# Weight splits in small pieces, first inputs with landings of their own, later inputs loaded by ScalarE's queue

## The chip, the cores and the metric

The kernel runs on one core of a Trainium2 chip. The core has five engines with instruction streams of their own: TensorE (PE, with its weight loads PEld), VectorE (DVE), ScalarE (ACT), GpSimd (POOL) and SyncE (SP), which issues transfers. The metric is device time in microseconds. Before the change the median of three runs was 930.46 us (929.79 to 933.54).

## The reference

Sixteen images of 256 tokens with 192 channels go through a tower of five blocks, all in float32:

```
h = L0_tok(x)                     # windowed attention, 12 heads, queries max-pooled: 256 -> 128 tokens
h = h + L0_attn(layernorm(h))     # random-feature attention, projection, residual, layer norm
h = h + L0_ffn(layernorm(h))      # one of 3 experts per image, 192 -> 768 -> 192, GELU
h = h + L1_attn(layernorm(h))     # selective scan over the tokens, 16 states per channel
h = h + L1_ffn(layernorm(h))      # 192 -> 128 -> 192, output product, layer norm
```

All matrix products of the large weights are done in float16 parts: a weight is kept as a high part (its float16 rounding) and a low part (the remainder), and so is the other operand. This is why each weight must be split once, after it has landed and before its first product. x is split in the same way for every image.

## The kernel before, in words

The 16 images are worked on in G = 4 groups of GB = 4. Each group passes three threads: attention (the token attention, image by image), middle (random-feature attention and experts, the group at once) and scan (the selective scan and the last feed-forward block). program() runs G + 2 = 6 stages; in stage s the attention of group s, the middle of group s - 1 and the scan of group s - 2 stand beside each other. So stage 0 holds one thread, stage 1 two, stages 2 and 3 three.

Each engine has its own generator for each thread, and each generator yields between its turns. program() gives each turn a position between 0 and 1 from the tables T_TIMES, M_TIMES and S_TIMES and the spans beside them, sorts all turns of a stage by position and emits them in that order. There is no dynamic scheduling: the order of instructions on an engine is fixed, and an instruction waits on semaphores, with all behind it.

An image's attention has seven turns (T_TIMES has 3 for each). On VectorE these are: less_max for three banks of scores (reduce_max at L1326 and the difference at L1330), transposed_lo (L1311) with query_max between, values_lo (L1306), and the division by the row sums (L1364, L1370). ScalarE's turns have the exponentials (L625), the transposed copies (L629), and the evacuations of queries, keys (L604, L601) and values (L613) for the next image. TensorE has scores (L888, L890), transposes (L900), the projections of the next image (L818 to L822) and the weighted values (L914 to L916). GpSimd has the query masks (queries(), L445 and L448) and the split of an input (split_x(), L435 to L438), and in the scan the weights and the sums of products (L540, L533).

The weights come in NCH = 10 chunks through two halves of `stage`, which lies in the scan's memory. Chunks 0 and 1 are the attentions' weights (576 and 1152 columns), 2 to 4 the three experts (768), 5 to 9 the scan's (1280). load_chunk(c) on SyncE waits until chunk c - 2 is wholly split, and issues the load. split_chunk(c) on ScalarE writes the high parts (L583, L584, for experts also L588 and L590); split_chunk(c) on VectorE waits for all of them and writes the low parts (L1253, L1254, L1258). The setup thread has one turn for a whole chunk: chunks 1 to 6 in stage 0, 7 to 9 in stage 1, with positions from 0.12 to 1 on both engines. Chunks 1 to 4 must be split before the middle of group 0 uses them, all of them before its last product.

x is loaded by SyncE, image after image, into the one buffer x_raw (load_x(), L339), each when the image before has been split, and in the queue's order among the chunks and stores. GpSimd splits image b + 2 of a group at the start of image b's turns; image 0 of the next group at the end of the stage, image 1 at the start of the next.

Of the kernel before, what the change touches and what calls it, by code (L numbers as in the profile page):

```python
# [41 lines left out]
E, F = 3, 768  # L42
# [3 lines left out]
GB = 4  # L46
# [38 lines left out]
def tower(nc, x_t, w_att0, w_att1, w_exp, b_exp, w_scan, tproj_in, tbq_in, tbv_in, rows_in, rf_in, wg_in, w2_in, b2_in,  # L85
          a_in, dbias_in, fw1_in, fw2_in, fwo_in, fb_in, out):
    ctx = ExitStack()
    with ctx:
# [128 lines left out]
        x_in = signal("x_in", 16 * GB)  # L217
# [49 lines left out]
        SETUP_SPAN = (0.12, 1)  # L267
        T_SPAN, M_SPAN, S_SPAN = (0, 0.97), (0, 1), (0, 0.99)
        S_TIMES = 2 * NT * [1.3] + [3, 4, 2, 3, 4, 4, 3, 2, 3]
        SETUP = (range(1, 7), range(7, NCH))  # L270
# [5 lines left out]
        def program(attention, middle, scan, setup=None):  # L276

            for s in range(G + 2):
# [7 lines left out]
                if setup and s < 2:  # L286
                    threads.append((setup(s), len(SETUP[s]) * [1], SETUP_SPAN))
# [9 lines left out]
        for c in range(NCH):  # L297
            landed[c % 2] += 16 * (3 if 2 <= c < 2 + E else 1)
            D_STAGE.append(landed[c % 2])

# [16 lines left out]
        def _(e):  # L317
# [24 lines left out]
            load_x(0, 0)  # L342
# [11 lines left out]
            load_chunk(1)  # L354
            e.dma_start(featrow[0:64, :], rf_in[:, :]).then_inc(d_small, 16)
# [5 lines left out]
            load_x(0, 1)  # L361
            load_chunk(2)
            load_chunk(3)
            load_x(0, 2)
# [18 lines left out]
            for s in range(1, G):  # L383
                for b in range(2, GB):
                    if s > 1:
                        load_x(s, b)
                for b in range(2):
                    if s + 1 < G:
                        load_x(s + 1, b)
                if s >= 2:  # L390
                    store(s - 2)
            store(G - 2)
            store(G - 1)
# [4 lines left out]
        def _(e):  # L398
# [28 lines left out]
            def split_x(g, b):  # L427

                n = b % 2
                wait(e, x_in, g, 16 * (b + 1))  # L430
# [4 lines left out]
                e.tensor_copy(tx_h[:, n, :, :], x_raw[:, :, :]).then_inc(x_hi.sem, 1)  # L435
# [28 lines left out]
            def attention(g):  # L464
                if g == 0:
                    split_x(g, 0)
                split_x(g, 1)
# [16 lines left out]
                if g + 1 < G:  # L484
# [1147 lines left out]
```

## Time and profile before

| | |
|---|---|
| median of 3 runs | 930.46 us |
| profiled execution | 933.17 us |
| its span | 931.4 us |
| granted TensorE clock, mean | 0.881 |
| busy: PE, DVE, POOL, ACT | 74%, 69%, 46%, 42% |
| chain that ended last | PE 43%, DVE 34%, issue 9%, ACT 9%, POOL 4%, DMA 1% |

The page of the profile gives the busy time of each engine, the chain of work that ended last, and the costliest groups of instructions. "Idle before" is the time in which an engine had nothing to run ahead of an instruction, with what released it. By the times of VectorE's instructions the stages end at about 120, 268, 463, 652, 818 and 931 us. The busy shares are means over stages of different kinds: stage 0 has one thread, stages 4 and 5 lack the attention. So the rows below are taken from stages 0 and 1, where the setup thread runs, and two from stage 2.

### The profile page before, as it was taken

What the parts mean: (1) busy time and instruction counts of PE and PEld (TensorE: products, weight loads), DVE (VectorE), ACT (ScalarE), POOL (GpSimd) and SP (SyncE); (2) the same over time, 40 slices, a digit from 0 to 9 for tenths busy, and PEclk for the clock granted to TensorE, in tenths of its full rate; (3) what the DMA queues carried; (4) which work ended last, traced back from release to release, by engine and by line L of the source; (5) the groups of instructions that cost most, each with busy time, mean ns of one, the idle gap of its engine ahead of it and who ended that gap; (6) DMA issues with size and microseconds to landing.
All of it is one profiled execution on the core that took longest, in us unless ns stands there. A gap on an engine that the chain in (4) does not pass through costs nothing.

```text
span 931.4 us, 12672 instructions
## 1 busy us (share of the span) xinstructions
PE 692.9 (74%) x4458; PEld 463.2 (50%) x4458; DVE 640.7 (69%) x1068; ACT 387.3 (42%) x644; POOL 430.9 (46%) x480
## 2 busy tenths in 40 slices
PE   3764578958769997789589997797599858657743
PEld 2553455947625674458345763484257427322222
DVE  3456644465458678985677779957785894479983
ACT  2263436235555643444546443533563332253410
POOL 4021223021236773741376656612557563279961
PEclk9876779878879999999889997999899878889985
DMA  5133211000000000000000000000000000000000
GB/s 155 46 123 116 83 62 68 12 1 1 12 12 12 1 12 2 1 2 1 28 25 1 1 2 0 1 2 1 18 1 1 1 0 2 1 17 1 0 1 17
DMA packets 8877, 19.59 MB, mean 21 GB/s; under 512 B 1992, under 2 KB 4712, under 8 KB 8048
## 3 DMA queue, kind: packets, MB, share of 16 engines
q1 hardware_dynamic: 8816, 18.78, 6.0%
q8 instruction: 38, 0.62, 0.3%
q14 instruction: 23, 0.19, 0.1%
HBM read 17.20 MB, written 1.57 MB: 20 GB/s over the span
## 4 chain that ended last, share of the span: by engine, by line
PE 43%; DVE 34%; issue 9%; ACT 9%; POOL 4%; DMA 1%; DVEq 0%; POOLq 0%; SPq 0%; ACTq 0%
DVE scan_arena L1510 9%; DVE scan_arena L1501 5%; PE ps L818 4%; PE ps L822 4%; PE ps L821 4%; PE ps L820 4%; PE ps L819 4%; PE ps L1103 4%; PE ps L1055 3%; PE ps L1031 2%; PE ps L1044 2%; PE ps L1019 2%; DVE scan_arena L1517 2%; POOL ln_rs L457 2%; DVE ln_st L1264 2%
## 5 line engine op out<-in xcount | busy, mean ns | idle before, releaser
L540 POOL TENSOR_TENSOR scan_arena<-scan_arena,s_x 128x512 f32<-128x512 f32 x96 | 153.3, 1597 | 102.1 <-ACT scan_arena L753 102.1
L1510 DVE TENSOR_TENSOR_SCAN scan_arena<-scan_arena 128x512 f32<-128x512 f32 x96 | 168.4, 1754 | 3.3
L818 PE MATMUL ps<-x_h,sw_h 128*128 128x512 f16 x200 | 84.0, 420 | 105.6 <-DVE scan_arena L1517 53.5
L533 POOL TENSOR_TENSOR scan_arena<-scan_arena 128x512 f32<-128x512 f32 x88 | 128.2, 1457 | 23.4 <-DVE scan_arena L1517 23.3
L744 ACT ACTIVATE scan_arena<-s_dt,a_all 128x512 f32<-128x512 f32 x96 | 68.4, 716 | 74.8 <-DVE scan_arena L1510 74.7
L818 PEld LDWEIGHTS ps<-x_h,sw_h 128*128 128x128 f16 x200 | 20.8, 104 | 152.3 <-DVE scan_arena L1517 75.9
L819 PE MATMUL ps<-x_l,sw_h 128*128 128x512 f16 x200 | 82.8, 414 | 0.0
L1501 DVE SCALAR_TENSOR_TENSOR scan_arena<-ps,ra_all,scan_arena 128x512 f32<-128x512 f32 x96 | 71.0, 740 | 16.8 <-POOL scan_arena L540 14.2
L820 PE MATMUL ps<-x_h,sw_l 128*128 128x512 f16 x200 | 82.4, 412 | 0.0
L821 PE MATMUL ps<-x_d,sw_d 128*128 128x512 f16 x200 | 82.4, 412 | 0.0
L822 PE MATMUL ps<-x_e,sw_d 128*128 128x512 f16 x200 | 82.3, 411 | 0.0
L445 POOL TENSOR_TENSOR t_qm<-t_qa,headmask 128x1024 f32<-128x1024 f32 x16 | 30.4, 1901 | 89.4 <-DVE t_qa L1295 89.4
L1517 DVE SCALAR_TENSOR_TENSOR scan_arena<-ps,scan_arena 128x512 f32<-128x512 f32 x96 | 65.8, 686 | 4.2 <-PE ps L822 2.2
L625 ACT ACTIVATE t_p<-t_p 128x512 f32<-128x512 f32 x48 | 29.9, 625 | 74.7 <-DVE t_p L1330 74.6
L753 ACT ACTIVATE scan_arena<-scan_arena 128x512 f32<-128x512 f32 x96 | 59.6, 625 | 1.3
L454 POOL TENSOR_SCALAR ln_ve<-ln_mv 128x4 f32<-128x4 f32 x16 | 3.7, 231 | 109.7 <-DVE ln_mv L1267 109.7
L1326 DVE TENSOR_REDUCE t_mx<-ps 128x4 f32<-128x512 f32 x48 | 32.7, 680 | 17.0 <-PE ps L888 16.7
L1311 DVE TENSOR_TENSOR t_p<-ps,t_p 128x512 f16<-128x512 f32 x48 | 32.6, 682 | 16.9 <-ACT t_p L629 16.8
L900 PE MATMUL ps<-ident,t_p 128*128 128x128 f32 x192 | 34.1, 308 | 9.0 <-DVE t_p L1330 7.4
L435 POOL CAST tx_h<-x_raw 128x512 f16<-128x512 f32 x16 | 9.7, 608 | 67.1 <-DMA x_raw<-in_x_t_dram 67.1
L888 PE MATMUL ps<-t_ka,t_qm 128*128 128x128 f32 x256 | 37.3, 307 | 0.7 <-POOL t_qmr L448 0.7
L559 POOL TENSOR_SCALAR kn_ve<-kn_mv 128x4 f32<-128x4 f32 x8 | 1.9, 232 | 77.5 <-DVE kn_mv L1267 77.5
(266 smaller groups left out, 1811.9 us busy)
## 6 DMA issues: line engine op xcount, KB each, us to landing
scan_arena<-in_w_scan_dram SPq DMA_DIRECT2D x5, 1280.0 KB
x_raw<-in_x_t_dram SPq DMA_DIRECT2D x16, 256.0 KB, 3.1
scan_arena<-in_w_exp_dram SPq DMA_DIRECT2D x3, 768.0 KB
w<-in_w_dram SPq DMA_DIRECT2D x1, 1728.0 KB
out_dram<-scan_arena SPq DMA_DIRECT2D x4, 384.0 KB, 2.6
scan_arena<-in_w_att_dram SPq DMA_DIRECT2D x1, 1152.0 KB
scan_arena<-in_w_att_dram SPq DMA_DIRECT2D x1, 576.0 KB
tproj<-in_tproj_dram SPq DMA_DIRECT2D x1, 144.0 KB, 2.5
```

The costliest lines, as they stand in the source:

```text
L533: tt(s_acc[:, half, :], s_acc[:, half, :], s_h[:, k % NH, :], ALU.add).then_inc(s_sum.sem, 1)
L540: tt(s_w[:, i % NW, :], s_w[:, i % NW, :], s_x[:, i // N1, :], ALU.mult).then_inc(s_wxs.sem, 1)
L744: act(s_a[:, i % NA_, :], s_dt[:, i // N1, :], ACT.Exp, scale=a_all[:, i:i + 1]).then_inc(s_as.sem, 1)
L753: act(s_w[:, i % NW, :], s_a[:, i % NA_, :], ACT.Copy, bias=-1.0).then_inc(s_ws.sem, 1)
L818: mm(o, a[0], b[0], start=True, stop=False)
L819: mm(o, a[0], b[1], start=False, stop=False)
L820: mm(o, a[1], b[0], start=False, stop=False)
L821: mm(o, a[2], b[2], start=False, stop=False)
L822: return mm(o, a[3], b[3], start=False, stop=True)
L1501: stt(out=w, in0=bank(scan_bank(g, i, 0)), scalar=ra_all[:, i:i + 1], in1=w, op0=ALU.mult, op1=ALU.mult).then_inc(s_bx.sem, 1)
L1510: e.tensor_tensor_scan(s_h[:, i % NH, :], s_a[:, i % NA_, :], s_w[:, i % NW, :], 0.0, ALU.mult, ALU.add).then_inc(s_hs.sem, 1)
L1517: stt(out=st, in0=bank(scan_bank(g, k, 1)), scalar=1.0 / WS, in1=st, op0=ALU.mult, op1=ALU.mult).then_inc(s_pr.sem, 1)
```

## The change

Each chunk's split becomes several turns of the setup thread, four on ScalarE and three on VectorE, some of them empty. ScalarE's turns lie between 0.04 and 0.94 of a stage, VectorE's between 0.1 and 1. VectorE's first low part waits only for ScalarE's first high part. Stage 0 has chunks 1 to 5, stage 1 chunks 6 to 9. The four images of group 0 get landings of their own (x_raw and three parts of s_dt and s_x, which the scan uses much later) with a semaphore each, and SyncE issues all four early. The other twelve images land in x_raw and are issued by ScalarE at the start of an image's turns, two images ahead, after a wait for GpSimd's split of the image before. GpSimd splits them two turns later than before within an image, and also across the border of a group. SyncE has the chunks and, behind them, the four stores.

```diff
-        SETUP_SPAN = (0.12, 1)
+        SETUP_SPAN, LATE_SPAN = (0.04, 0.94), (0.1, 1)
-        SETUP = (range(1, 7), range(7, NCH))
+        SETUP = (range(1, 6), range(6, NCH))
...
-        def program(attention, middle, scan, setup=None):
+        def program(attention, middle, scan, setup=None, parts=0, span=None):
...
-                    threads.append((setup(s), len(SETUP[s]) * [1], SETUP_SPAN))
+                    threads.append((setup(s), parts * len(SETUP[s]) * [1], span))
...
+        def landing(g, b):
+
+            if g or b == 0:
+                return x_raw[:, :, :]
+            return (s_dt[:, 0, :], s_dt[:, 1, :], s_x[:, 0, :])[b - 1].rearrange("p (a t) -> p a t", a=2)
...
-            def load_x(g, b):
-                if b:
-                    wait(e, x_lo, g, 2 * b)
-                else:
-                    again(e, x_lo, g, 2 * GB)
-                e.dma_start(x_raw[:, :, :], x_t[g * GB + b, :, :, :]).then_inc(x_in.sem, 16)
+            def load_x(b):
+                e.dma_start(landing(0, b), x_t[b, :, :, :]).then_inc(x_in0[b], 16)
...
             load_chunk(1)
+            for b in range(1, GB):
+                load_x(b)
...
-            load_x(0, 3)
-            load_chunk(5)
-            load_chunk(6)
-            for b, c in enumerate(range(7, NCH)):
-                load_x(1, b)
+            for c in range(5, NCH):
                 load_chunk(c)
-            load_x(1, 3)
...
-                    if b + 2 < GB:
-                        split_x(g, b + 2)
-                    yield
-                    yield
+                    yield
+                    yield
+                    n = GB * g + b + 2
+                    if n < NB:
+                        split_x(n // GB, n % GB)
...
                 act(w_hi, stage[:, c % 2, 0, 0:n], ACT.Copy, scale=scale).then_inc(c_hi[c], 1)
+                yield
                 act(w_d, stage[:, c % 2, 1, 0:n], ACT.Copy, scale=scale).then_inc(c_hi[c], 1)
+                yield
                 if 2 <= c < 2 + E:
                     r = slice(F * (c - 2), F * (c - 1))
                     e.wait_ge(c_mem, 7)
                     act(w1_e[0:CR, r], stage[0:CR, c % 2, 1, 0:n], ACT.Copy, scale=scale).then_inc(c_hi[c], 1)
+                yield
+                if 2 <= c < 2 + E:
                     for p in (64, 96):
                         act(w1_e[p:p + 1, r], b_stage[p:p + 1, c % 2, :], ACT.Copy, scale=scale).then_inc(c_hi[c], 1)
+                yield
...
+                def load_x(n):
+
+                    h_, b_ = divmod(n, GB)
+                    wait(e, x_lo, (n - 1) // GB, 2 * ((n - 1) % GB) + 2)
+                    e.dma_start(landing(h_, b_), x_t[n, :, :, :]).then_inc(x_in.sem, 16)
...
                 for b in range(GB):
+                    if GB <= GB * g + b + 2 < NB:
+                        load_x(GB * g + b + 2)
                     yield
                     exp_chunk(b, 0)
...
-                e.wait_ge(c_hi[c], 2 if not 2 <= c < 2 + E else 5)
+                e.wait_ge(c_hi[c], 1)
                 stt(out=w_lo, in0=stage[:, c % 2, 0, 0:n], scalar=scale, in1=w_hi, op0=ALU.mult, op1=ALU.subtract).then_inc(c_lo[c], 1)
+                yield
+                e.wait_ge(c_hi[c], 2)
                 stt(out=w_d[64:P], in0=stage[64:P, c % 2, 1, 0:n], scalar=scale, in1=w_d[64:P], op0=ALU.mult,
                     op1=ALU.subtract).then_inc(c_lo[c], 1)
+                yield
                 if 2 <= c < 2 + E:
                     r = slice(F * (c - 2), F * (c - 1))
+                    e.wait_ge(c_hi[c], 5)
                     stt(out=w1_e[96:97, r], in0=b_stage[96:97, c % 2, :], scalar=scale, in1=w1_e[96:97, r],
                         op0=ALU.mult, op1=ALU.subtract).then_inc(c_lo[c], 1)
+                yield
...
-            program(attention, middle, scan, setup)
+            program(attention, middle, scan, setup, 4, SETUP_SPAN)
...
+            program(attention, middle, scan, setup, 3, LATE_SPAN)
```

## Rows read from the trace of the kernel before

**Rows 1.** Windows: length; PE, PEld, DVE, ACT, POOL busy (instructions); clock, DMA share, GB/s.
```profile
0.00:120.00 120.00, 63.98 (x438) 49.97 (x438) 63.85 (x101) 43.93 (x68) 27.45 (x46) 0.80 0.33 113
...
190.00:195.00 5.00, 0.62 (x8) 0.39 (x5) 4.40 (x5) 1.30 (x3) 1.07 (x2) 0.99 0.00 0
```

**Rows 2.** Timeline of VectorE, stage 0: start, length, instruction; idle before and releaser bracketed.
```profile
21.15 0.16 DVE L1230 TENSOR_SCALAR ra_all<-a_all 128x24 f32<-128x24 f32 x1
...
38.01 1.36 DVE L1253 SCALAR_TENSOR_TENSOR aw_l<-scan_arena,aw_h 128x1152 f16<-128x1152 f32 x1 [1.53 <-ACT aw_d L584]
...
52.91 0.96 DVE L1253 SCALAR_TENSOR_TENSOR w_l<-scan_arena,w_h 128x768 f16<-128x768 f32 x1 [1.40 <-ACT w_e L590]
...
55.87 0.69 DVE L1326 TENSOR_REDUCE t_mx<-ps 128x4 f32<-128x512 f32 x1
...
69.90 2.19 DVE L1253 SCALAR_TENSOR_TENSOR w_l<-scan_arena,w_h 128x768 f16<-128x768 f32 x1 [3.44 <-ACT w_e L590]
...
72.12 1.68 DVE L1254 SCALAR_TENSOR_TENSOR w_d<-scan_arena,w_d 64x768 f16<-64x768 f32 x1
...
85.22 0.96 DVE L1253 SCALAR_TENSOR_TENSOR w_l<-scan_arena,w_h 128x768 f16<-128x768 f32 x1 [3.04 <-ACT w_e L590]
...
100.09 1.49 DVE L1253 SCALAR_TENSOR_TENSOR sw_l<-scan_arena,sw_h 128x1280 f16<-128x1280 f32 x1
...
111.81 1.49 DVE L1253 SCALAR_TENSOR_TENSOR sw_l<-scan_arena,sw_h 128x1280 f16<-128x1280 f32 x1 [1.70 <-ACT sw_d L584]
```

**Rows 3.** Chain of waits in order of time, stage 1: start, length, what.
```profile
139.04 1.27 ACT sw_h L583
...
144.61 0.70 DVE t_mx L1326
...
188.00 1.27 ACT sw_h L583
...
193.97 1.02 DVE arena L1423 x2
```

**Rows 4.** VectorE's split lines: duration in ns, least/median/most; first and last start.
```profile
L1254 DVE SCALAR_TENSOR_TENSOR sw_d<-scan_arena,sw_d x5: 1487/1489/1490, 101.6 to 232.2; 64x1280 f16<-64x1280 f32 x5
L1254 DVE SCALAR_TENSOR_TENSOR w_d<-scan_arena,w_d x3: 955/955/1681, 53.9 to 86.2; 64x768 f16<-64x768 f32 x3
...
L1258 DVE SCALAR_TENSOR_TENSOR w_e<-arena,w_e x3: 953/954/955, 54.9 to 87.2; 1x768 f16<-1x768 f32 x3
```

**Rows 5.** ScalarE's split lines, the same view.
```profile
L583 ACT ACTIVATE w_h<-scan_arena x3: 826/842/843, 48.8 to 81.1; 128x768 f16<-128x768 f32 x3
...
L590 ACT ACTIVATE w_e<-arena x6: 838/838/839, 51.1 to 84.3; 1x768 f16<-1x768 f32 x6
```

**Rows 6.** Timelines of ScalarE and VectorE: instructions that waited.
```profile
17.14 0.49 ACT L613 ACTIVATE t_vh<-ps 128x384 f16<-128x384 f32 x1 [1.88 <-PE ps L822]
...
162.41 0.81 ACT L697 ACTIVATE arena<-ps 128x768 f32<-128x768 f32 x1 [2.99 <-PE ps L1031]
...
173.28 0.37 DVE L1399 TENSOR_TENSOR arena<-ps,pairmask 128x204 f32<-128x204 f32 x1 [2.11 <-PE ps L1044]
...
204.78 0.63 ACT L625 ACTIVATE t_p<-t_p 128x512 f32<-128x512 f32 x1 [3.47 <-DVE t_p L1330]
```

**Rows 7.** Timelines of SyncE and GpSimd, stage 0.
```profile
40.83 0.57 SPq L329 DMA_DIRECT2D scan_arena<-in_w_exp_dram  x1
...
46.31 0.61 POOL L435 CAST tx_h<-x_raw 128x512 f16<-128x512 f32 x1 [25.50 <-DMA x_raw<-in_x_t_dram]
...
69.38 1.90 POOL L445 TENSOR_TENSOR t_qm<-t_qa,headmask 128x1024 f32<-128x1024 f32 x1
```

**Rows 8.** DMA issues of the page: count, KB each, median us to landing.
```profile
x_raw<-in_x_t_dram SPq DMA_DIRECT2D x16, 256.0 KB, 3.1
```

**Rows 9.** Timelines of ScalarE and GpSimd, stage 2.
```profile
319.03 0.50 ACT L613 ACTIVATE t_vh<-ps 128x384 f16<-128x384 f32 x1
...
335.62 0.61 POOL L435 CAST tx_h<-x_raw 128x512 f16<-128x512 f32 x1
```

More of the change, by code:

```diff
@@ L216, in tower @@
         ln_eps, ln_rstd, ln_dup = signal("ln_eps", 8), signal("ln_rstd", 4), signal("ln_dup", 3)
-        x_in = signal("x_in", 16 * GB)
+        x_in, x_in0 = signal("x_in", 16 * GB), [once(f"x_in0_{b}") for b in range(GB)]
         x_hi, x_lo = signal("x_hi", GB), signal("x_lo", 2 * GB)
@@ L332, in load_chunk @@
                         e.dma_start(b_stage[r:r + 1, c % 2, :], b_exp[c - 2:c - 1, :]).then_inc(d_stage[c % 2], 16)
-            def load_x(g, b):
-                if b:
-                    wait(e, x_lo, g, 2 * b)
-                else:
-                    again(e, x_lo, g, 2 * GB)
-                e.dma_start(x_raw[:, :, :], x_t[g * GB + b, :, :, :]).then_inc(x_in.sem, 16)
+            def load_x(b):
+                e.dma_start(landing(0, b), x_t[b, :, :, :]).then_inc(x_in0[b], 16)
             load_chunk(0)
-            load_x(0, 0)
+            load_x(0)
             for dst, src in ((tbq_a[:, :], tbq_in[0:P, :]), (tbq_r[0:CR, :], tbq_in[P:C, 0:1]), (tbq_r[CR:P, :], tbq_in[P:C, 1:2])):
@@ L360, in _ @@
             e.dma_start(fb1_c[:, :], fb_in[0:P, 0:1]).then_inc(d_small, 16)
-            load_x(0, 1)
             load_chunk(2)
             load_chunk(3)
-            load_x(0, 2)
             load_chunk(4)
@@ L381, in store @@
                 e.dma_start(out[GB * g:GB * g + GB, :, :].rearrange("b p c -> p b c"), k_y[:, :, :]).then_inc(o_out.sem, 16)
[L383 to L393, printed above, removed]
+            for g in range(G):
+                store(g)
             e.wait_ge(o_out.sem, 16 * G)
@@ L427, in split_x @@
             def split_x(g, b):
-                n = b % 2
-                wait(e, x_in, g, 16 * (b + 1))
+                n, x_raw = b % 2, landing(g, b)
+                if g:
+                    wait(e, x_in, g - 1, 16 * (b + 1))
+                else:
+                    e.wait_ge(x_in0[b], 16)
                 if b >= 2:
@@ L434, in split_x @@
                     again(e, t_vps, g, GB - 1 + b)
-                e.tensor_copy(tx_h[:, n, :, :], x_raw[:, :, :]).then_inc(x_hi.sem, 1)
+                e.tensor_copy(tx_h[:, n, :, :], x_raw).then_inc(x_hi.sem, 1)
                 wait(e, x_hi, g, b + 1)
@@ L466, in attention @@
                     split_x(g, 0)
-                split_x(g, 1)
+                    split_x(g, 1)
                 yield
@@ L483, in attention @@
                     yield
-                if g + 1 < G:
-                    split_x(g + 1, 0)
                 yield
@@ L783, in setup @@
                 for c in SETUP[s]:
-                    split_chunk(c)
-                    yield
-            split_chunk(0)
-            program(attention, middle, scan, setup)
+                    yield from split_chunk(c)
+            for _ in split_chunk(0):
+                pass
+            program(attention, middle, scan, setup, 4, SETUP_SPAN)
         @block.tensor
@@ L1562, in setup @@
                 for c in SETUP[s]:
-                    split_chunk(c)
-                    yield
-            split_chunk(0)
-            program(attention, middle, scan, setup)
+                    yield from split_chunk(c)
+            for _ in split_chunk(0):
+                pass
+            program(attention, middle, scan, setup, 3, LATE_SPAN)
 def kernel(**inputs):
```

## The prediction

> **What bounds the kernel now.** I read the windows by stage first, then the chain of waits, then VectorE's timeline of stage 0, then the lines of the two splitting helpers. In stage 0, where only the first attention runs, no engine is full: TensorE works 63.98 us of 120 and VectorE 63.85 [rows 1]. Work there goes round a ring in small turns (scores on TensorE, maximum and difference on VectorE, exponential on ScalarE, transposes on TensorE), so whatever stands between two turns is paid. The weight splits stand there. For each chunk VectorE first waits until ScalarE has written all of the chunk's high parts, and then does its own two or three instructions in one go. The six first instructions of such chunks show the waits in brackets: 1.53, 1.40, 3.44, 3.04, none and 1.70 us, together 11.1 [rows 2]. The chain of waits shows the same in stage 1: from 139.04 to 144.61 it runs through one chunk alone, and from 188.00 to 193.97 through another [rows 3]. The reader is to see that VectorE's next attention instruction ends each of these stretches.
>
> **Splits before.** VectorE's work in stage 0: chunk 1 takes 1.36 and the same again for its second piece, 2.7; chunks 2 and 4 take 0.96 + 0.955 + 0.954 = 2.9 each; chunk 3 takes 2.19 + 1.68 + 0.95 = 4.8; chunks 5 and 6 take 2 x 1.49 = 3.0 each [rows 2, 4]. That is 19.3, and with the waits 30.4 us on the path. Stage 1 has chunks 7 and 8 on it with 5.57 and 5.97 us [rows 3]; the third chunk stands beside TensorE's expert products and costs nothing. Before: 41.9 us.
>
> **Splits after.** Each chunk is cut in pieces with a turn of attention or middle between them, VectorE's some turns later than ScalarE's, so its waits for ScalarE should all go (11.1 us). I wrote out the order that program() makes from the new spans and asked of each piece whether its engine was idle there before.
> Stage 0, VectorE: both pieces of chunk 1 stand between maximum turns, on the path, 2.7. Of chunk 2 two stand so, 1.9; the third follows the first low part of the transposed weights, where VectorE next needs ScalarE's evacuation. Chunk 3: one lies under the weighted values on TensorE, one half under a transpose (0.5), one hidden. Chunk 4: two on the path, 1.9. Chunk 5: two of 1.49, both on, since the last image has no next projections to hide them, 3.0.
> Stage 0, ScalarE: a chunk of the experts is five copies of 0.84 in four pieces, a chunk of the scan two of 1.27 [rows 3, 5]. The first one comes before the value evacuation, which waits 1.88 anyway [rows 6]; most others fall while it waits for VectorE. One piece of chunk 4 stands between two copies that the next value evacuation is behind: 0.8. The stage keeps 10.8 of 30.4 and gives back 19.6, of which some 3.0 + 1.7 are chunk 6, now in stage 1.
> Stage 1 now has four chunks. Chunk 6: ScalarE's two pieces fall in waits for TensorE, VectorE's first delays the query-key copies by 0.6. Chunk 7: ScalarE's piece stands before a feature exponential that waits 2.99, VectorE's before a mask product that waits 2.11 [rows 6]. Where chunk 8 was, TensorE is nearly through at 190 (0.62 us busy in the next 5) [rows 1], so 2.6 of the 5.97 were needed by its output projection anyway, and VectorE's second piece of chunk 7 fits in them. Chunk 8 has ScalarE's pieces before exponentials that wait 3.47 [rows 6]; its second VectorE piece I take at 0.8 and chunk 9's first at 0.8. Kept: 0.6 + 2.6 + 1.6 = 4.8 of 11.5; gain 6.7.
> Bounds: all pieces hidden gives 41.9 - 2.6 = 39 us; all of them on the path is the rival below.
>
> **First inputs.** GpSimd waited for x, as at 46.31, where the load stood in SP's queue behind chunk 3 [rows 7]. That wait (25.50) is mostly cover: the query masks behind it are read after the weighted values, and VectorE was not ready before 55.87 [rows 2]. Loads with landings of their own take it away. By itself that is worth 0 now (bounds 0 and 2, the length of the input split that stood ahead of the masks); with the turn some 6 us earlier the late masks would have been the next wait. The three early loads (768 KB) stand ahead of the small tables and chunk 2 in SP's queue. Chunk 3 with the same bytes and an x behind it had landed 5.5 us after its issue [rows 7]; the small tables behind them are first read at 21.15 [rows 2]. A chunk's load is still issued when VectorE has finished the chunk two before it. By the order, ScalarE's first piece of a chunk comes at least five attention turns after that, some 15 us in stage 0, against these 5.5: hidden.
>
> **Later inputs on ScalarE's queue.** Twelve loads leave SP and stand ahead of the exponentials of an image. An issue takes 0.57 on SP [rows 7]: 12 x 0.57 = 6.8 us of ScalarE. They stand where it waits for the maximum of the next scores; I take 0.5 on the path, bounds 0 and 6.8. Each load first waits for GpSimd's split of the input before it, five turns back; behind it are the exponentials and, in later stages, the scan's, for which VectorE and GpSimd wait. GpSimd's split comes two turns after the load and x lands in 3.1 us [rows 8]. In stage 2 GpSimd took up such an input at 335.62, 16 us after ScalarE's value evacuation at 319.03 [rows 9]: 3.1 fits. In stage 2 two more splits of GpSimd (2 us each) fall among the scan's tiles instead of at the edges of the stage: 0 to 4, I take 0.5. SP keeps only the stores, which wait for nothing new.
>
> **A rule on the shared port.** Chunk 3's first two low parts took 2.19 and 1.68 where 0.96 is usual, and GpSimd masked queries meanwhile, from 69.38 on [rows 2, 4, 7]. Two such pieces cost 1.95 extra. In the new order one piece of chunk 4 and one of chunk 8 follow a query maximum, which starts that masking, so as many pieces are exposed as before; net 0.
> The Trainium skill (SBUF — State Buffer, SBUF: two separate sides) calls this port pair an exclusive lock, which a VectorE instruction with two SBUF inputs and a GpSimd instruction take by turns, the loser blocked for the whole instruction. By that rule, with which the rows agree, spreading the pieces makes more meetings likely; if all six masked images caught a pair it would be the 12 us of the rival below.
>
> **Sum.** 19.6 + 6.7 - 0.5 - 0.5 = 25.3 us. The profiled execution took 933.17 with a span of 931.4; it would be 907.9. It lies 2.7 above the median 930.46, and from the median I get 905.2. Stages 2 to 5 are otherwise untouched.
>
> **Rivals.**
> 1. Only half of the pieces hide. The new pieces come to 14.3 (VectorE) and 3 x 5 x 0.84 + 2 x 1.27 = 15.1 (ScalarE, chunk 1's left out) in stage 0, and 4 x 2 x (1.49 + 1.27) = 22.1 in stage 1, 51.5 in all; the sum has 15.6 of them on the path (30%). With half on it, 25.8, the gain is 41.9 - 25.8 - 1 = 15 and the time 915. For it: a ring passes on every delay, and a piece ends in the middle of another engine's turn. Against: the idle rows, mostly longer than a piece. Chance 0.20.
> 2. The shared port: six masked images (three in stage 0, three in stage 1) each catch two pieces at 1.95 extra, +11.7: 917. For it the two long rows, against it the written order. Chance 0.07.
> 3. Slower: the pieces become the path. ScalarE and VectorE are the two engines of the ring, and a piece ahead of a turn delays it wholly; stage 1 has one chunk more. With all 51.5 us on the path the gain is 41.9 - 51.5 - 1 = -10.6, time 941; it turns from faster to slower where 41 of the 51.5 (80%) are on it. Against: in stage 1 TensorE's work covers most. Chance 0.04.
> 4. The queue move costs: a load waits until GpSimd has split, and GpSimd waits for the landing, 12 x (0.57 + 3.1) = 44 us if every one counts. With half of them, 22: 927, no change. Against: the 16 us above. Chance 0.05.
> 5. More: the denser ring also shortens TensorE's slow spells (granted clock 0.80 in stage 0 [rows 1]) and nearly all pieces hide: gain 34, time 896. Chance 0.12.
> The forecast has 0.52.
>
> **How the numbers follow.** The likeliest time is 905; its own range is 899 to 911. To hold the time 8 times in 10 the range reaches into rivals 1 and 2 above and 5 below: 893 to 920. A measurement of this kernel can tell 0.5%, 4.7 us, from no change. Faster by more than that (below 925.8): the forecast, 1, 2, 5 and a part of 4, 0.93. Within: 0.04. Slower: 0.03.
>
> **What would show it.** Right: stage 0 ends near 100 us, not 120, and stage 1 is some 141 long, not 148; VectorE's idle time before the low parts of stage 0 falls from 11.1 to under 2; GpSimd's idle time for x in stage 0 goes; stages 2 to 5 keep their length within 2 us. Wrong: low parts still long after ScalarE; low parts of 2 us beside query masks in number; ScalarE idle at the input loads for GpSimd; a split chunk's DMA as what ScalarE waits for; stage 1 longer than before.

## The result and the profile after

The changed kernel took 903.88 us (median of 4 runs, 902.2 to 904.23) beside 931.89 us for the kernel before on the same chip (929.79 to 933.54): a ratio of 0.970, 95% interval 0.968 to 0.972, or 28 us less. The forecast was 905. The profiled execution took 903.58 us with a span of 901.8.

All runs below are told by their ratio to the kernel before, whose median in the comparisons lay between 931.9 and 934.0 us. An interval is about 0.002 to 0.003 to either side, so two ratios can be told apart from about 0.003, some 3 us.

First the windows of the changed kernel, cut at VectorE's last residual of the attention (L1325) for stage 0 and at its instruction for s_dt (L1501) for the others. The columns are those of [rows 1].

```profile
0.00:97.44 97.44, 59.97 (x438) 47.97 (x438) 59.21 (x100) 41.55 (x66) 27.25 (x46) 0.89 0.35 120
97.44:240.69 143.25, 113.87 (x854) 92.83 (x855) 77.73 (x163) 67.63 (x112) 32.80 (x38) 0.81 0.08 29
240.69:432.77 192.08, 160.23 (x1105) 107.85 (x1103) 146.74 (x256) 89.05 (x155) 104.85 (x115) 0.93 0.02 6
...
788.50:901.80 113.30, 65.19 (x252) 27.31 (x252) 91.26 (x106) 34.60 (x51) 83.16 (x77) 0.82 0.02 7
```

And the two of the kernel before in which something changed, cut in the same way:

```profile
0.00:120.09 120.09, 64.04 (x438) 49.97 (x438) 63.85 (x101) 43.93 (x68) 27.45 (x46) 0.80 0.33 113
120.09:267.61 147.52, 114.01 (x854) 92.69 (x855) 74.94 (x161) 65.18 (x110) 29.57 (x38) 0.83 0.05 17
```

Stage 0 lost 22.65 us and stage 1 4.3. Stages 2 to 5 took 661.1 us for 663.8; in the twelve other profiles below, none of which changes those stages' arithmetic, they took between 662.5 and 666.1, so no part of these 2.7 us is explained by a mechanism. Stage 1 scatters in the same way: in five profiles below with the same four chunks in it (later inputs by SyncE, one buffer, one span, doubled high parts, doubled low parts) it took 139.4 to 142.0 us, so 143.25 is a long one (the kernel before has 147.52, and the run below with the loads alone, whose stage 1 is split as before, 146.4). One stage of one profile is good to 2 or 3 us, the ratio is better.

In stage 0 the same 438 matrix instructions kept TensorE busy for 59.97 us, not 64.04, at a granted clock of 0.89 for 0.80. Part of what looks like shorter waits is shorter matrix work.

VectorE's low parts in stage 0, which answer to [rows 2]: start, length, instruction.

```profile
34.45 1.35 DVE L1256 SCALAR_TENSOR_TENSOR aw_l<-scan_arena,aw_h 128x1152 f16<-128x1152 f32 x1
38.48 1.35 DVE L1259 SCALAR_TENSOR_TENSOR aw_d<-scan_arena,aw_d 64x1152 f16<-64x1152 f32 x1
...
61.68 0.95 DVE L1256 SCALAR_TENSOR_TENSOR w_l<-scan_arena,w_h 128x768 f16<-128x768 f32 x1
66.83 0.96 DVE L1259 SCALAR_TENSOR_TENSOR w_d<-scan_arena,w_d 64x768 f16<-64x768 f32 x1
70.85 1.30 DVE L1265 SCALAR_TENSOR_TENSOR w_e<-arena,w_e 1x768 f16<-1x768 f32 x1
76.14 1.40 DVE L1256 SCALAR_TENSOR_TENSOR w_l<-scan_arena,w_h 128x768 f16<-128x768 f32 x1
```

No bracket is left: all 11.1 us of VectorE's waits for ScalarE are gone. The pieces of one chunk begin 2.7 to 5.2 us apart, with attention's instructions and waits between them. Two of the thirteen low parts stand beside GpSimd (1.30 and 1.40 for 0.95); the 2.19 and 1.68 of [rows 2, 4] have no like.

GpSimd's input splits and query masks, which answer to [rows 7], and the page's row for the loads, which answers to [rows 8]:

```profile
45.79 0.60 POOL L426 CAST tx_h<-s_x 128x512 f16<-128x512 f32 x1
57.52 1.90 POOL L436 TENSOR_TENSOR t_qm<-t_qa,headmask 128x1024 f32<-128x1024 f32 x1 [9.75 <-DVE t_qa L1303]
...
69.35 0.61 POOL L426 CAST tx_h<-x_raw 128x512 f16<-128x512 f32 x1 [8.56 <-DMA x_raw<-in_x_t_dram]
```

```profile
x_raw<-in_x_t_dram ACTq DMA_DIRECT2D x12, 256.0 KB, 2.7
```

Where GpSimd waited 25.50 us for x at 46.31, it now takes up the input at 45.79 without a wait, and at the masks it waits for VectorE's queries: it is ahead of the ring. Its waits for x are not all gone, as the 8.56 at 69.35 shows (an input of the next group); in stage 0 they come to 19.0 us, where they were 61.6. TensorE's scores waited for a mask once in stages 0 and 1 of the kernel before, for 0.7 us, and never in those of the changed kernel.

The chain of waits in stage 1 no longer runs through a whole chunk as in [rows 3], but still through single pieces:

```profile
160.80 0.60 DVE x_e L1298
161.40 0.03 issue
161.43 1.16 DVE sw_d L1259
...
162.95 0.29 DVE t_qa L1303
```

In stage 2, which answers to [rows 9], ScalarE's load and GpSimd's cast of the input stand 13 us apart, far more than the 2.7 of the landing:

```profile
304.88 0.34 ACTq L626 DMA_DIRECT2D x_raw<-in_x_t_dram  x1
...
317.95 1.54 POOL L426 CAST tx_h<-x_raw 128x512 f16<-128x512 f32 x1
```

### The profile page after: what moved, and what is told of

It is laid out like the page before. It is cut to its first block, busy times and chain, and to the rows that moved or that the text cites. A ratio compares the mean times of both kernels' runs of the same rounds, so it can differ in the third digit from the quotient of the medians.

```text
span 901.8 us, 12672 instructions
## 1 busy us (share of the span) xinstructions
PE 686.8 (76%) x4458; PEld 460.5 (51%) x4458; DVE 639.4 (71%) x1068; ACT 387.4 (43%) x644; POOL 431.1 (48%) x480
## 4 chain that ended last, share of the span: by engine, by line
PE 43%; DVE 34%; issue 10%; ACT 6%; POOL 5%; DMA 1%; DVEq 0%; POOLq 0%; SPq 0%; ACTq 0%
DVE scan_arena L1518 10%; DVE scan_arena L1509 5%; PE ps L821 5%; PE ps L825 4%; PE ps L824 4%; PE ps L823 4%; PE ps L822 4%; PE ps L1106 3%; PE ps L1058 3%; PE ps L1034 3%; PE ps L1047 2%; PE ps L1022 2%; PE ps L891 2%; POOL ln_rs L448 2%; DVE scan_arena L1525 2%
## 5 line engine op out<-in xcount | busy, mean ns | idle before, releaser
L530 POOL TENSOR_TENSOR scan_arena<-scan_arena,s_x 128x512 f32<-128x512 f32 x96 | 151.3, 1576 | 102.1 <-ACT scan_arena L756 102.1
L1319 DVE TENSOR_TENSOR t_p<-ps,t_p 128x512 f16<-128x512 f32 x48 | 32.5, 681 | 14.4 <-ACT t_p L630 14.3
L891 PE MATMUL ps<-t_ka,t_qm 128*128 128x128 f32 x256 | 39.4, 318 | 0.0
L1481 DVE SCALAR_TENSOR_TENSOR h<-ps,m_w,h 128x192 f32<-128x192 f32 x16 | 6.7, 418 | 45.5 <-PE ps L1108 45.5
L891 PEld LDWEIGHTS ps<-t_ka,t_qm 128*128 128x128 f32 x256 | 37.8, 231 | 1.4 <-issue 0.4
```

Source lines behind the costliest of these rows:

```text
L530: tt(s_w[:, i % NW, :], s_w[:, i % NW, :], s_x[:, i // N1, :], ALU.mult).then_inc(s_wxs.sem, 1)
L891: last = mm(o, t_qm[:, w, 2 * j:2 * j + 2, :], t_ka[:, w, :], start=True, stop=True)
```

## Experiments: which edit brings the time

**The pieces alone.** The kernel before with the split in pieces, the two spans and five chunks in stage 0; split_chunk as in the change; inputs loaded as before, by SyncE in its old order into one buffer.

```diff
-        SETUP_SPAN = (0.12, 1)
+        SETUP_SPAN, LATE_SPAN = (0.04, 0.94), (0.1, 1)
-        SETUP = (range(1, 7), range(7, NCH))
+        SETUP = (range(1, 6), range(6, NCH))
...
```

> The kernel before with the pieces, the two spans and five chunks in stage 0; all inputs still come through x_raw on SyncE's queue in the old order. My theory (pieces carry the gain, the loads only keep GpSimd from being the next wait) expects nearly the whole gain: 903 to 910 us. The rival that the moved loads are worth as much as the pieces, since the split turns now come earlier than the inputs behind the chunks in SyncE's queue, expects 912 to 922, with GpSimd's masks (L445) as what the scores of stages 0 and 1 wait for.

Measured: 932.67 us, ratio 1.0004 (0.9986 to 1.0022). Nothing. I had expected nearly all of the gain. The rival of this expectation had the mechanism, the masks, but only 912 to 922 us for it. SyncE, GpSimd, one wait of TensorE and one low part of VectorE of this kernel in stage 0, by their times, and then, from the view of waits, what TensorE's scores waited for (us in all, times, longest):

```profile
47.19 0.61 POOL L435 CAST tx_h<-x_raw 128x512 f16<-128x512 f32 x1 [26.06 <-DMA x_raw<-in_x_t_dram]
...
52.80 3.78 PE L893 MATMUL ps<-t_ka,t_qm 128*128 128x128 f32 x16 [5.69 <-POOL t_qmr L448]
...
63.13 0.95 DVE L1267 SCALAR_TENSOR_TENSOR w_e<-arena,w_e 1x768 f16<-1x768 f32 x1
64.16 0.55 SPq L329 DMA_DIRECT2D scan_arena<-in_w_exp_dram  x1
...
67.20 0.59 SPq L339 DMA_DIRECT2D x_raw<-in_x_t_dram  x1
...
75.20 0.61 POOL L435 CAST tx_h<-x_raw 128x512 f16<-128x512 f32 x1 [22.46 <-DMA x_raw<-in_x_t_dram]
77.15 1.90 POOL L445 TENSOR_TENSOR t_qm<-t_qa,headmask 128x1024 f32<-128x1024 f32 x1
```

```profile
PE ps L893 <- POOL t_qmr L448: 16.7, 2, 11.0
```

SyncE of the kernel before at the same two loads:

```profile
55.91 0.55 SPq L329 DMA_DIRECT2D scan_arena<-in_w_exp_dram  x1
...
59.06 0.59 SPq L339 DMA_DIRECT2D x_raw<-in_x_t_dram  x1
```

and SyncE of the changed kernel at the first of them, chunk 4:

```profile
57.05 0.55 SPq L335 DMA_DIRECT2D scan_arena<-in_w_exp_dram  x1
```

It is one chain. The input behind chunk 3 is loaded no later than before (at 42.03 for 42.23, and GpSimd takes it up at 47.19 for 46.31), but the attention is earlier, so TensorE's scores wait 5.69 us for the mask behind it. That wait holds up VectorE and with it the pieces of chunk 2: the last of them ends at 64.08. SyncE's load of chunk 4 waits for this piece, since both chunks use one half of the stage, and is issued at 64.16, not 55.91. Behind it in SyncE's queue, in order, stand the experts' second weights and then x, at 67.20 for 59.06. GpSimd casts x at 75.20 and masks the next queries behind it in its own queue, and TensorE's scores wait 11.0 us for the mask. So one late input delays the pieces, and through them the load that the next input stands behind. The spreading alone delays this load little: in the changed kernel, with the same pieces and no late input, it is issued at 57.05, 1.1 us later than before. (In stage 1 the pieces and the fourth chunk delay more: the load of chunk 9 is issued at 144.65 before, 162.99 after the change and 182.16 here, with an input behind it, and the scores wait another 6.8 us.)

The pieces did their work (VectorE's waits for ScalarE vanished), and the late inputs took all of it back: stage 0 took 115.1 us, 5.0 less than before, and stage 1 151.2, 3.7 more.

**The loads alone.** The changed kernel with each chunk split in one turn, the old span and six chunks in stage 0; the landings and ScalarE's loads are kept.

```diff
-        SETUP_SPAN, LATE_SPAN = (0.04, 0.94), (0.1, 1)
+        SETUP_SPAN = (0.12, 1)
-        SETUP = (range(1, 6), range(6, NCH))
+        SETUP = (range(1, 7), range(7, NCH))
...
```

> The changed kernel with whole chunks again: one turn per chunk, span 0.12 to 1 on both engines, six chunks in stage 0; the landings and ScalarE's loads stay. My theory expects no gain worth the name: 929 to 933 us against 932 before. The rival that the loads carry a part expects 915 to 925.

Measured: 932.49 us, ratio 1.0005 (0.9990 to 1.0020), as expected. One row of its waits in stage 0, and one low part of its timeline:

```profile
POOL tx_h L426 <- DMA x_raw<-in_x_t_dram: 6.5, 3, 2.7
```

```profile
69.35 1.11 DVE L1251 SCALAR_TENSOR_TENSOR w_l<-scan_arena,w_h 128x768 f16<-128x768 f32 x1 [3.44 <-ACT w_e L580]
```

GpSimd's waits for x fell from 61.6 us to 12.1 in stage 0 (the 6.5 of the row and 5.6 for the first of the new landings), and the time did not move: GpSimd was not what the ring waited for. The 3.44 us in front of the low part stand as in [rows 2]. So the gain of 28 us comes only from two edits together, of which each alone is worth 0.

**Later inputs by SyncE.** The four landings stay; the other twelve loads go back to SyncE, each placed one or two chunk loads earlier in its queue than before the change.

```diff
-            for c in range(5, NCH):
-                load_chunk(c)
+            for kind, k in (("x", 4), ("c", 5), ("x", 5), ("c", 6), ("c", 7), ("x", 6), ("c", 8), ("x", 7), ("c", 9)):
+                (load_later if kind == "x" else load_chunk)(k)
```

> The changed kernel with the twelve later inputs issued by SyncE, each after the same wait for GpSimd's split, in an order interleaved with the chunks and stores; GpSimd's order is kept. My theory (ScalarE's twelve issues and their wait cost some 0.5 us) expects 903 to 905. The rival that loads on ScalarE cost, because it stands still for GpSimd with its exponentials behind, expects 898 to 901; the rival that ScalarE's queue helps, because no input stands behind a chunk, expects 906 to 912.

Measured: 905.69 us, ratio 0.9711 (0.9695 to 0.9727), not told apart from 0.9698, though just above the 903 to 905 that I had expected.

**One buffer again.** All sixteen loads by SyncE into x_raw, each still ahead of the chunk load that it stood behind before the change.

```diff
-            return (s_dt[:, 0, :], s_dt[:, 1, :], s_x[:, 0, :])[b - 1].rearrange("p (a t) -> p a t", a=2)
+            return x_raw[:, :, :]
...
+            load_x(2)
+            load_x(3)
             load_chunk(3)
```

> Pieces as in the changed kernel, but every input lands in the one buffer x_raw and every load is SyncE's, each as early in its queue as its buffer allows, ahead of the chunk that it stood behind in the kernel before. If the pieces alone gained nothing because inputs stood behind waiting chunks in SyncE's queue, the order is enough and four landings are not needed: 903 to 907 us. If the landings matter by themselves: 912 or more.

Measured: 905.13 us, ratio 0.9698 (0.9671 to 0.9726). Neither the four landings nor ScalarE's queue is needed. What the input's half of the change brings is the order: an input is no longer loaded so late, behind chunk loads that wait for pieces, that the masks behind it keep the scores waiting. (Some inputs still stand behind a chunk load here, as that of image 4 at 61.99 behind chunk 4 at 58.97, but well ahead of their use; the scores waited for no mask in stages 0 and 1.) One part is untested: GpSimd's later turn for the splits is in every kernel with the new loads, and no run has the old turn with them. In both orders a split stands ahead of the next masks in GpSimd's queue, so the later turn by itself would not have spared the masks the late input at 75.20; that is argued, not run.

## Experiments: which part of the split's new order counts

**Whole chunks, moved in time only.** New loads, new spans (ScalarE from 0.04, VectorE from 0.1), five chunks in stage 0, but each chunk in one turn.

```diff
-            program(attention, middle, scan, setup, 4, SETUP_SPAN)
+            program(attention, middle, scan, setup, 1, SETUP_SPAN)
...
-            program(attention, middle, scan, setup, 3, LATE_SPAN)
+            program(attention, middle, scan, setup, 1, LATE_SPAN)
```

> The changed kernel with each chunk split in one turn again on each engine, but ScalarE's turn at 0.04 to 0.94 and VectorE's at 0.1 to 1 and five chunks in stage 0. The waits of VectorE for ScalarE (11.1 us in stage 0) should go, the pieces that a gap hides should not. My theory (11.1 us of waits, the rest of the 28 by hiding) expects about half of the gain: 914 to 920 us. The rival that all of it is the later VectorE turn expects 903 to 907; the rival that it is the small pieces expects 925 or more.

Measured: 925.13 us, ratio 0.9924 (0.9907 to 0.9940): 7 of the 28 us, where I had expected 12 to 18. Two rows of its waits in stage 0:

```profile
DVE t_p L1311 <- ACT t_p L626: 12.1, 6, 4.2
...
PE ps L913 <- DVE t_vl L1306: 10.5, 3, 5.5
```

the same two of the kernel before:

```profile
DVE t_p L1311 <- ACT t_p L629: 4.6, 6, 1.2
...
PE ps L914 <- DVE t_vl L1306: 12.3, 3, 9.9
```

and of the changed kernel:

```profile
DVE t_p L1319 <- ACT t_p L630: 2.7, 4, 0.9
...
PE ps L917 <- DVE t_vl L1314: 6.3, 3, 2.7
```

No low part waits for ScalarE here, so that wait of 11.1 us is gone as in the changed kernel; but ScalarE's whole block (five copies) now stands in front of the transposed copies that VectorE wants, 12.1 us for the 4.6 of the kernel before. Most of the wait moved to this next consumer. VectorE's whole block stands in front of the values' low parts, as it did before the change (10.5 us for 12.3); only the small pieces bring that down, to 6.3. Small pieces are worth the other 21 us.

**Pieces, but both engines in one span.**

```diff
-        SETUP_SPAN, LATE_SPAN = (0.04, 0.94), (0.1, 1)
+        SETUP_SPAN, LATE_SPAN = (0.12, 1), (0.12, 1)
```

> The changed kernel with both engines' pieces in one span, 0.12 to 1. VectorE's pieces then come with, or ahead of, ScalarE's. If it matters that VectorE's pieces are later, its waits return, 1 to 3 us for each of nine chunks: 910 to 920 us. If only the small size matters: 903 to 906.

Measured: 914.13 us, ratio 0.9812 (0.9787 to 0.9837), 10.6 us above the changed kernel. VectorE in stage 0:

```profile
62.62 0.95 DVE L1265 SCALAR_TENSOR_TENSOR w_e<-arena,w_e 1x768 f16<-1x768 f32 x1 [1.03 <-ACT w_e L584]
...
78.14 0.95 DVE L1265 SCALAR_TENSOR_TENSOR w_e<-arena,w_e 1x768 f16<-1x768 f32 x1 [4.03 <-ACT w_e L584]
80.73 2.14 DVE L1256 SCALAR_TENSOR_TENSOR w_l<-scan_arena,w_h 128x768 f16<-128x768 f32 x1
...
93.43 0.95 DVE L1265 SCALAR_TENSOR_TENSOR w_e<-arena,w_e 1x768 f16<-1x768 f32 x1 [2.42 <-ACT w_e L584]
```

The waits for ScalarE are back in front of the third pieces, 7.5 us in all, and one piece beside GpSimd's masking took 2.14 us. It is ScalarE's span that this edit moves (it was 0.04 to 0.94); VectorE's began at 0.1 and hardly moves.

**More work on ScalarE.** In chunks 1 to 9 the first high part is written twice: 10.0 us more on ScalarE.

```diff
+                if c:
+                    act(w_hi, stage[:, c % 2, 0, 0:n], ACT.Copy, scale=scale).then_inc(c_dup, 1)
+                    e.wait_ge(c_dup, c)
                 act(w_hi, stage[:, c % 2, 0, 0:n], ACT.Copy, scale=scale).then_inc(c_hi[c], 1)
```

> The changed kernel with ScalarE's first high part of chunks 1 to 9 done twice (10.0 us more of ScalarE: 1.15, 3 x 0.84, 5 x 1.27). This asks how much of ScalarE's pieces the gaps hide. The prediction's working (nearly all of ScalarE's first pieces hidden) expects 904 to 907; with half on the path 909; as the path 914.

Measured: 904.86 us, ratio 0.9701 (0.9678 to 0.9724). Ten microseconds of ScalarE cost 0.3, which can't be told from nothing.

**More work on VectorE.** The same with VectorE's first low part: 11.7 us more.

```diff
+                if c:
+                    stt(out=w_lo, in0=stage[:, c % 2, 0, 0:n], scalar=scale, in1=w_hi, op0=ALU.mult, op1=ALU.subtract).then_inc(c_dup, 1)
+                    e.wait_ge(c_dup, c)
                 stt(out=w_lo, in0=stage[:, c % 2, 0, 0:n], scalar=scale, in1=w_hi, op0=ALU.mult, op1=ALU.subtract).then_inc(c_lo[c], 1)
```

> The changed kernel with VectorE's first low part of chunks 1 to 9 done twice (11.7 us more of VectorE: 1.35, 3 x 0.96, 5 x 1.49). In the prediction the first parts of chunks 1, 2 and 5 to 9 lie partly on the path, some 6 of the 11.7: 908 to 911. If the pieces hide better than I worked out, which the shorter stage 0 suggests: 905 to 908. As the path: 915.

Measured: 915.24 us, ratio 0.9824 (0.9799 to 0.9849), 11.7 us above the changed kernel (give or take 3): paid in full, where I had expected about half. Stage 0 of this kernel:

```profile
0.00:104.33 104.33, 64.54 (x438) 51.78 (x438) 64.94 (x105) 41.64 (x66) 27.26 (x46) 0.81 0.32 112
```

VectorE's busy time rose by 5.7 us, the stage by 6.9, and TensorE's busy time by 4.6 for the same 438 instructions, at a clock of 0.81 for 0.89. How much of the 6.9 is the pieces' own time and how much the slower clock, this run can't tell. Stage 1, with as much work added, took 142.0 us: 1.1 to 2.6 more than the four others with its split, and 1.2 less than the changed kernel's. The profile is of the fastest of the four executions (912.59), and shows 9.0 of the 11.7 us: 6.9 in stage 0, and the rest in stages 2 to 5, within their scatter. So stage 0 pays; that the whole is paid in full is read from the ratio, and no profile shows where the rest is paid.

**Less work on VectorE.** The two low parts of chunks 1 to 9 are replaced by one multiplication of the high part each, f16 to f16 (w_l below, w_d in the same way), so the low parts written are not the true ones.

```diff
-                stt(out=w_lo, in0=stage[:, c % 2, 0, 0:n], scalar=scale, in1=w_hi, op0=ALU.mult, op1=ALU.subtract).then_inc(c_lo[c], 1)
+                if c:
+                    ts(w_lo, w_hi, 2.0 ** -12, None, ALU.mult).then_inc(c_lo[c], 1)
...
```

> In chunks 1 to 9 VectorE's first two low parts are replaced by one multiplication of the high part each, f16 to f16, which should be several times shorter, so the low parts written are not the true ones. Those instructions take 11.4 us in stage 0 and 11.9 us in stage 1 after the change. If they are on the path in stage 0 in full, stage 0 falls by as much as VectorE's busy time there, some 7 to 9 us, to 88 to 90, stage 1 by at most 3, and the time is 892 to 897. By the shares in my sum (10.0 of 14.3 us of VectorE's pieces of stage 0 on the path) stage 0 falls by 5 to 6: 896 to 899. If the doubled low parts had cost only by the clock, which is high already here, it falls by less than 3: 900 to 904.

Measured: 898.30 us, ratio 0.9617 (0.9598 to 0.9637), 7.5 us below the changed kernel. The replacing instruction of 1280 columns (least, median, most in ns), and the windows of stages 0 and 1:

```profile
L1257 DVE TENSOR_SCALAR sw_l<-sw_h x5: 483/483/485, 85.8 to 207.4; 128x1280 f16<-128x1280 f16 x5
```

```profile
0.00:93.05 93.05, 56.45 (x438) 45.43 (x438) 52.65 (x99) 41.46 (x66) 27.35 (x46) 0.92 0.37 126
93.05:232.80 139.75, 112.80 (x854) 92.25 (x855) 69.88 (x163) 67.76 (x112) 30.11 (x38) 0.82 0.09 30
```

VectorE's busy time fell by 6.6 us in stage 0 and by 7.9 in stage 1, together 14.4, and the time by half of that. I had expected 896 to 899 by the shares of my sum, and it is that. By stages the picture is plainer than by sums. Stage 0 fell by 4.4 us, two thirds of the 6.6; stage 1, at 139.75, is 3.5 below the changed kernel's long one but inside the 139.4 to 141.0 of the four others, so most of its 7.9 us were hidden already. What an instruction costs depends on the stage and on which way it is changed: in stage 0 adding 5.7 us cost 6.9 and taking away 6.6 gave 4.4, and in stage 1 neither moved the stage beyond its scatter. That other waits stand close behind a removed one would explain the difference; it is argued, not shown.

**One chunk more in stage 0, one less.**

```diff
-        SETUP = (range(1, 6), range(6, NCH))
+        SETUP = (range(1, 7), range(7, NCH))
```

> The opposite: chunks 1 to 6 are split in stage 0 and 7 to 9 in stage 1, as before the change, but in small pieces. With VectorE's pieces paid in full in stage 0, stage 0 ends at 100.5 to 102, stage 1 is 0 to 1.5 shorter, and the time is 905.5 to 908. Rival, a piece costs the same in either stage: 903 to 905.5. By my prediction's sum chunk 6 was worth 3.0 (its instructions) in stage 0 and cost 0.6 in stage 1, so 906.3.

Measured with six chunks: 908.65 us, ratio 0.9734 (0.9714 to 0.9753), 3.4 us above five.

> Chunk 5 is split in stage 1 instead of stage 0 (four chunks in stage 0, five in stage 1); all else as after the change. If VectorE's pieces are paid in full in stage 0 and mostly hidden beside TensorE's expert products in stage 1 (which the doubled low parts point to), stage 0 loses 2 x 1.49 = 3 us or somewhat more and ends at 93 to 95 instead of 97.4, stage 1 grows by at most 1.5, and the time is 900 to 902.5. Rival: a piece costs the same in either stage, since both stages pass every delay on; then stage 0 ends near 94.5, stage 1 grows by 3 and the time stays 903 to 906. Second rival: the doubled low parts cost time only because the slower ring had a lower granted clock (0.81 for 0.89); then the clock of stage 0 stays 0.89 here and its gain is under 1.5 us.

Measured with four: 913.62 us, ratio 0.9779 (0.9746 to 0.9811), 7.5 us above five, where I had expected less than five. Stages 0 and 1 with six:

```profile
0.00:102.87 102.87, 61.80 (x438) 49.23 (x438) 61.22 (x102) 43.97 (x68) 28.04 (x46) 0.87 0.36 120
102.87:241.87 139.00, 107.19 (x854) 87.68 (x855) 74.75 (x161) 65.39 (x110) 30.93 (x38) 0.87 0.08 25
```

and with four:

```profile
0.00:98.54 98.54, 59.88 (x438) 48.29 (x438) 56.48 (x97) 39.51 (x64) 27.28 (x46) 0.91 0.30 98
98.54:249.06 150.52, 116.46 (x846) 95.35 (x847) 82.31 (x164) 69.70 (x113) 35.11 (x38) 0.76 0.11 41
```

With four chunks stage 0 is no shorter than with five, though VectorE works 2.7 us less in it: either the fifth chunk hides at the stage's end, or the wider spread of the other four costs as much. And stage 1, which was to cover the chunk with TensorE's products, grows by 7.3 us over the changed kernel's long one (by 8.5 to 11 over the five others), at a clock of 0.76 for 0.81. My reasoning that stage 1 hides what stage 0 pays does not hold for a fifth chunk. Why one chunk costs stage 1 more than its 3.0 us of VectorE and 2.5 of ScalarE is not settled; the lower clock accounts for 2.6 us of TensorE's busy time.

**GpSimd takes the first low parts.** A version meant to beat the changed kernel: ScalarE writes the scaled weights over the landed piece, GpSimd subtracts the high part.

```diff
+                if c:
+                    e.wait_ge(c_hi[c], 1)
+                    act(stage[:, c % 2, 0, 0:n], stage[:, c % 2, 0, 0:n], ACT.Copy, scale=scale).then_inc(c_sc[c], 1)
...
+                    e.wait_ge(c_sc[c], 1)
+                    tt(w_lo, stage[:, c % 2, 0, 0:n], w_hi, ALU.subtract).then_inc(c_lo[c], 1)
```

> Everything that the kernel computes is kept, but the first low part of chunks 1 to 9 is made by GpSimd: ScalarE writes the scaled f32 weights over the landed piece (one more copy of up to 1.27 us a chunk, 10 us in all, which was free when the high part was doubled), and GpSimd subtracts the high part from it. VectorE loses 5.7 us of instructions in stage 0 and 5.9 in stage 1; GpSimd, busy 27 of 97 and 33 of 143 us, gains an estimated 8.8 and 9.6 (its masking of 1024 elements takes 1.90). If VectorE's instructions alone are what is paid, and GpSimd's place is free, the gain is about that of the shortened low parts (which took some 13 us off VectorE and 7 off the time): 4 to 7 us, 0.962 to 0.966 of the time before, or 896 to 900 beside 932. Rival: GpSimd's pieces delay the query masks and the input splits behind them in its queue, and VectorE's instructions with two SBUF operands run long beside them (2.19 for 0.96 was seen); then the time is 904 to 912, 0.970 to 0.979, and the trace shows such long instructions and waits for t_qm, t_qmr or the input's low parts.

Measured: 903.64 us, ratio 0.9690 (0.9666 to 0.9714): no different from the changed kernel. GpSimd's and VectorE's timelines in stage 1, and VectorE's second low parts by length (least, median, most in ns):

```profile
186.26 1.03 POOL L440 TENSOR_TENSOR t_qmr<-t_qr,headmask 64x512 f32<-64x512 f32 x1 [0.22 <-DVE t_qr L1320]
187.26 2.61 POOL L568 TENSOR_TENSOR sw_l<-scan_arena,sw_h 128x1280 f16<-128x1280 f32 x1
...
186.81 4.41 DVE L1274 SCALAR_TENSOR_TENSOR sw_d<-scan_arena,sw_d 64x1280 f16<-64x1280 f32 x1
```

```profile
L1274 DVE SCALAR_TENSOR_TENSOR sw_d<-scan_arena,sw_d x5: 1489/1489/4408, 90.7 to 214.4; 64x1280 f16<-64x1280 f32 x5
```

One of VectorE's pieces met two GpSimd instructions in a row and took 4.41 us for 1.49. It began at 186.81, GpSimd was done at 189.87, and 1.49 behind that is 191.36, beside its end at 191.22: it stood blocked until GpSimd had finished both. The Trainium skill (SBUF — State Buffer, SBUF: two separate sides) calls the shared port pair an exclusive lock that the winner holds for the whole instruction while "the other fully blocks". The row agrees, and here the block lasted through two GpSimd instructions. But it is one such piece of nine, 2.9 us, and the other eight have their usual lengths, so it does not account for all of the expected 4 to 7 us that did not come. GpSimd's pieces took 1.64 (768 columns) and 2.61 us (1280), and what took the rest of the gain is open. In the profile stages 0 and 1 took 235.1 us together for the changed kernel's 240.7, and stages 2 to 5, in which the edit changes nothing, took 666.0 for 661.1.

## Why the prediction came out right, and where its working did not

**VectorE's waits for ScalarE, 11.1 us.** All gone in stage 0, as worked out. The run with whole chunks shows that this term alone would have brought little (7 us in the whole kernel, with most of the wait moved to the transposed copies). The sum's other term, that small pieces stand in idle time, carried the result.

**Stage 0, predicted -19.6, measured -22.65.** The stage ended at 97.4, near the 100 that was to show it. Chunk 6 was put at 4.7 of the 19.6; with six chunks the stage ended at 102.9, 5.4 later. The other five chunks thus gave 17.2 for 14.9. The clock, which I put with rival 5 as a reason for more, rose from 0.80 to 0.89 and took 4.1 us off TensorE's busy time; I left it out of the sum, and it is large enough for the difference. That it is the cause is argued, not shown.

**Stage 1, predicted -6.7, measured -4.3.** The five profiles with the same stage lie 5.5 to 8.1 below 147.5, so the term is of the right size, as far as one stage of one profile can tell.

**Chunk 6 moved to stage 1.** Predicted -4.7 + 0.6 = -4.1; with six chunks in stage 0 the kernel was 3.4 us slower. Right, near the limit of what two ratios tell apart. The same reasoning, carried one chunk further, failed (four chunks, +7.5).

**First inputs, "by itself worth 0".** The loads alone brought 0, as said. The step behind it was right in kind and failed in size. I wrote that with the ring 6 us earlier the late masks would have been the next wait, and in the run with the pieces alone that wait came, 5.7 us long. But I took these 6 us to be all that was at stake, and gave them no price of their own; it is the whole 28 us. What I had not followed is that the wait feeds itself: the load of chunk c waits for the last piece of chunk c - 2, so a ring that is held up splits later, chunk 4's load goes out at 64.16 for 57.05 in the changed kernel, and everything behind that load in SyncE's queue goes with it, up to the next input and the next masks (11.0 us). The rows for it were there: SyncE issued chunk 3's load at 40.83 [rows 7], right behind VectorE's second low part of chunk 1 (38.01 and two of 1.36 [rows 2] give 40.7), and GpSimd took up the x behind it only at 46.31. The prediction survived this because the loads were moved in the same change. It asked of each new piece what is queued behind it on its own engine, but not what is queued behind the load that waits for it. One of its signs came only in part: GpSimd's idle time for x in stage 0 did not go, it fell from 61.6 to 19.0 us, none of which the scores waited for.

**Later inputs on ScalarE's queue, 0.5 us.** The twelve issues took 0.33 to 0.38 us each, not 0.57, 4.1 in all. With them on SyncE the kernel took 0.0013 more of the time before, which is no difference. The term of 0.5 is as good as 0. Nor did GpSimd's later splits cost anything that can be seen in stages 2 and 3.

**ScalarE's and VectorE's shares.** I had 0.8 us of ScalarE's pieces on the path in stage 0, and 10.0 of VectorE's 14.3. Doubled high parts cost nothing, so the hiding of ScalarE's first copies is confirmed. VectorE's share of 0.70 lies between the two answers of stage 0: 4.4 of 6.6 us given back (0.67), 6.9 for 5.7 paid.

**The shared port, net 0.** Low parts beside GpSimd ran 0.8 us long in stage 0 where two had run 1.95 long together. Rival 2 asked for six images with 1.95 each and did not happen.

**The rivals.** Rival 1 (915, half of the pieces paid) did not happen. With one span for both engines the time was 914.13, but by another mechanism, 7.5 us of waits for ScalarE. Rival 3 (slower) had no part in this kernel. Rival 4's mechanism, an input late by its queue, exists, but on the queue it was moved from. Rival 5's mechanism, the clock, is seen in stage 0 (4.1 us of TensorE's busy time) and not in stage 1 (0.81 for 0.83); its 896 did not come.

**Stages 2 to 5.** They were to keep their length within 2 us and took 2.7 less in this profile; no run shows a mechanism for it.

## What to carry to other kernels

When work is cut in pieces and spread among the turns of other work, its last piece comes later whenever that work is held up: look for every load that waits for it, and then at what stands behind that load in its queue, since a queue issued in order, like SyncE's here, hands the delay to transfers that have nothing to do with it. If the held-up work needs one of these, the delay feeds itself. Test the edits of a change one by one even where the sum comes out right: here each of the two was worth nothing alone, and two parts of the change (the landings, ScalarE's queue) brought nothing that can be measured. A filler piece of work wants to be small first (21 us here) and clear of its producer second (10.6 us); with whole blocks, most of a removed wait came back at the next consumer.

## What the runs showed of the hardware

A VectorE instruction with two SBUF operands that began 3.06 us before two consecutive GpSimd instructions were done took 4.41 us for 1.49. The multiplication f16 to f16 over 1280 columns took 0.483 us where the two-operand form takes 1.48. An issue of a 256 KB input took 0.33 to 0.38 us on ScalarE's queue. And the granted clock went with the density of the ring in stage 0: stage 0's 438 matrix instructions took 64.5 us of TensorE at 0.81 with 5.7 us more on VectorE, and 56.5 at 0.92 with 6.6 us less. Between profiles with stage 0 of like length it still differed (0.86 and 0.91 at 98.5 us), and which of the two drives the other is not shown. An edit of VectorE can thus move TensorE's busy time by several microseconds too, a term that the prediction's sum did not have.
